# A two-layer graph kernel on one core: another order of transfers and of VectorE's work in the prologue

**Profiler page.** One profiled execution on the slowest core, in us unless ns is written; L12 is line 12 of the kernel. 1 busy time (PEld: TensorE's weight loads), 2 busy tenths in 40 slices (PEclk: granted clock), 3 DMA queues, 4 the chain that ended last, 5 costly groups with the idle time before them and its releaser, 6 DMA issues.

```text
span 2278.9 us, 45616 instructions
## 1 busy us (share of the span) xinstructions
PE 1967.9 (86%) x13766; PEld 1752.1 (77%) x13767; DVE 1691.0 (74%) x2666; ACT 1684.2 (74%) x5987; POOL 1622.7 (71%) x1689
## 2 busy tenths in 40 slices
PE   1447989989989989989989989989998989989987
PEld 1426878878778888878878878878887878878887
DVE  6976777777777777777777777777777777777773
ACT  3247778788688788788778778778778778778782
POOL 3677777777777777777777777777777777777720
PEclk8768999999999999999999999999999999999998
DMA  7745545545545555545555445455445455455420
GB/s 218 235 144 169 163 149 173 161 155 173 163 153 174 161 155 172 159 154 174 158 154 175 155 155 176 153 159 174 152 154 179 151 163 175 147 162 175 150 83 8
DMA packets 133194, 362.42 MB, mean 159 GB/s; under 512 B 34235, under 2 KB 70523, under 8 KB 123195
## 3 DMA queue, kind: packets, MB, share of 16 engines
q0 software_dynamic: 89136, 319.65, 44.7%
q1 hardware_dynamic: 36893, 35.57, 5.0%
q10 hardware_dynamic: 7120, 6.71, 0.9%
HBM read 378.79 MB, written 12.85 MB: 172 GB/s over the span
## 4 chain that ended last, share of the span: by engine, by line
POOL 47%; issue 21%; DVE 10%; ACT 9%; PE 7%; DMA 4%; SPq 0%; DVEq 0%; POOLq 0%; ACTq 0%
POOL rows L461 44%; ACT xneg L558 6%; DMA xblk<-in_edge,bnow 4%; PE pB L711 4%; POOL xblk L450 3%; ACT xown L572 2%; DVE part L1152 2%; DVE hot L1129 1%; PE pF L711 1%; PE acc L711 1%; DVE xblk L1147 1%; DVE st L959 1%; DVE zT L1021 1%; ACT zT L635 1%; DVE gio L1011 1%
## 5 line engine op out<-in xcount | busy, mean ns | idle before, releaser
L461 POOL DMA_INDIRECT rows<-hsplit,sidxT x1563 | 1489.4, 953 | 480.9 <-issue 468.7
L558 ACT ACTIVATE xneg<-xblk,neg 128x96 f32<-128x96 f32 x2940 | 840.8, 467 | 322.7 <-DMA xblk<-in_edge,bnow 237.4
L711 PEld LDWEIGHTS pB<-h1T,Wih 128*128 128x128 f32 x4704 | 588.7, 206 | 42.2 <-issue 31.4
L711 PE MATMUL pB<-h1T,Wih 128*128 128x128 f32 x4704 | 598.9, 290 | 17.6 <-issue 14.0
L711 PE MATMUL acc<-rows,hot 128*128 x1764 | 422.1, 385 | 44.2 <-DMA rows<-hsplit,sidxT 30.7
L572 ACT ACTIVATE xown<-xblk,mask 128x96 f32<-128x96 f32 x1470 | 409.1, 462 | 0.0
L1143 DVE TENSOR_REDUCE part<-xneg 128x96 f32<-128x2880 f32 x98 | 309.0, 3153 | 90.0 <-ACT xneg L558 79.2
L711 PEld LDWEIGHTS acc<-rows,hot 128*128 128x128 f16 x1764 | 241.0, 138 | 166.3 <-issue 58.1
L711 PE MATMUL pB<-featT,W1e 96*128 96x128 f32 x2352 | 281.5, 277 | 0.2 <-ACT featT L513 0.2
L711 PEld LDWEIGHTS pB<-featT,W1e 96*128 96x128 f32 x2352 | 277.1, 194 | 5.4 <-ACT featT L513 0.4
L604 ACT ACTIVATE gio<-pB,gb 128x128 f32<-128x128 f32 x588 | 171.5, 362 | 141.9 <-PE pB L711 141.6
(11 more groups left out here) (191 smaller groups left out, 1837.3 us busy)
## 6 DMA issues: line engine op xcount, KB each, us to landing
rows<-hsplit,sidxT POOLq DMA_INDIRECT x1563, 2.7
xa<-in_x SPq DMA_DIRECT2D x49, 128.0 KB, 2.6
xf<-in_x SPq DMA_DIRECT2D x49, 128.0 KB
out<-ob SPq DMA_DIRECT2D x49, 128.0 KB
rows<-in_x SPq DMA_DIRECT2D x6, 896.0 KB, 8.1
Wih<-in_wih SPq DMA_DIRECT2D x3, 1024.0 KB, 9.4
hsplit<-W1h ACTq DMA_DIRECT2D x2, 896.0 KB, 6.9
hsplit<-W ACTq DMA_DIRECT2D x2, 896.0 KB, 4.1
```

What stands on the lines that cost most here:

```text
L461: pool.indirect_dma_start(rows[:, (u * GR + j) % RC, :], None, hsplit, bass.IndirectOffsetOnAxis(ap=sidxT[:, u * GR + j:u * GR + j + 1], a ...
L558: last = nc.scalar.activation(xnegT[:, :, k], xblk[r][:, k, :], ACT.Identity, bias=neg[:, r, k:k + 1])
L711: return nc.tensor.matmul(o, l, r, start=a, stop=b)
```

**Timings so far.**

| what | value |
|---|---|
| median of 3 runs | 2278.9 us (2278.59 to 2279.18) |
| profiled execution, its own time | 2280.76 us |
| its span in the trace | 2278.9 us, granted TensorE clock 0.949 of full speed |
| busy: PE, DVE, ACT, POOL | 1967.9, 1691.0, 1684.2, 1622.7 us |
| POOL row gathers, L461 | 1563, mean 953 ns |
| POOL busy in 1000 to 1500 us of the span | 379.33 us in 397 instructions |
| chain that ended last | POOL 47%, issue 21%, DVE 10%, ACT 9%, PE 7%, DMA 4% |
| `norms` of two groups, DVE, without an interruption | from 23.62 to 26.7 us |
| `stats` of one group, DVE | 2.39 + 0.58 us |
| ReLU and upper half of one group, ACT | 3.55 + 1.70 us |
| `hsplit` stores, ACT queue, issue to landing | 4.0 to 6.9 us |
| `x` groups, SyncE queue, issue to landing | median 8.1 us |
| multiplication 128x2880 f32 (L1147), DVE | mean 3147 ns |

**Task.**

```python
h = maximum(layernorm(x), 0)                          # (6250, 256)
agg = segment_sum(h[src], dst)                        # 200000 rows of h are gathered
h1 = relu(agg @ W_rel + b_rel + h @ W_root)           # 512 wide
i, f, g, o = split(h1 @ W_ih.T + b_ih + b_hh, 4)
x = x + (sigmoid(o) * tanh(sigmoid(i) * tanh(g))) @ W_fc + b_fc
h = maximum(layernorm(x), 0)
out1, out2 = segment_sum(edge_attr, dst), segment_max(edge_attr, dst)   # empty segment: 0
out3 = out1 / maximum(cnt, 1)
x = x + h + relu(concat(h, out1, out2, out3, u[0]) @ W1 + b1) @ W2 + b2
```

**Modification.** The three transfers that fetch single words of `dst` (the last of each chunk, into `prev`) are issued behind those of `x`. VectorE instead of GpSimd makes the lower halves. The scales come in batches of two, two and three groups. The copies of the raw indices and the tables stand behind all scales.

```diff
--- before.py
+++ after.py
@@ -333,13 +333,6 @@
 
             ends = dst.rearrange("(k p) -> k p", p=P)[:, P - 1:P]
             by_chunk = ends[0:(NCB - 1) * P, :].rearrange("(b c) o -> c (b o)", c=P)
-            sp.dma_start(prev[1:P, 0:NCB - 1].bitcast(i32), by_chunk[0:P - 1, :],
-                         allow_slow_non_contiguous=True).then_inc(l_e, 16)
-            sp.dma_start(prev[0:1, 1:NCB].bitcast(i32), by_chunk[P - 1:P, :],
-                         allow_slow_non_contiguous=True).then_inc(l_e, 16)
-            sp.dma_start(prev[1:TAIL, NCB - 1:NCB].bitcast(i32), ends[(NCB - 1) * P:NCH - 1, :],
-                         allow_slow_non_contiguous=True).then_inc(l_e, 16)
-
             def load_x(g):
                 sp.dma_start(xg[g], x[g * LNG * P:(g + 1) * LNG * P, :].rearrange("(t p) d -> p t d", p=P)).then_inc(l_x[g], 16)
 
@@ -353,6 +346,12 @@
                              ).then_inc(l_d, 16)
             for g in range(2, NG):
                 load_x(g)
+            sp.dma_start(prev[1:P, 0:NCB - 1].bitcast(i32), by_chunk[0:P - 1, :],
+                         allow_slow_non_contiguous=True).then_inc(l_e, 16)
+            sp.dma_start(prev[0:1, 1:NCB].bitcast(i32), by_chunk[P - 1:P, :],
+                         allow_slow_non_contiguous=True).then_inc(l_e, 16)
+            sp.dma_start(prev[1:TAIL, NCB - 1:NCB].bitcast(i32), ends[(NCB - 1) * P:NCH - 1, :],
+                         allow_slow_non_contiguous=True).then_inc(l_e, 16)
             sp.dma_start(xa[:, :], x[0:P, :]).then_inc(xa_in, 16)
             sp.dma_start(xf[:, :], x[0:P, :]).then_inc(xf_in, 16)
 
@@ -427,11 +426,6 @@
             nc.gpsimd.iota(colS[:, :, :], [[1, P], [0, ST]], 0, 0, allow_small_or_imprecise_dtypes=True)
             nc.gpsimd.memset(dtab[:, NCH:NCH + 32], NPAD + P)
             nc.gpsimd.memset(x1f[:, (NCB - 1) * P:K * F], 0.0).then_inc(zeroed, 1)
-
-            for g in range(NG):
-                pool.wait_ge(ln_h, g + 1)
-                nc.gpsimd.tensor_tensor(hs[g % len(hs)][:, :, D:2 * D], hg[g % 3], hs[g % len(hs)][:, :, 0:D],
-                                        ALU.subtract).then_inc(ln_split, 1)
 
             h_written(pool)
             pool.wait_ge(sidx_ready, 1)
@@ -970,6 +964,11 @@
                 ts(rs_s[:, w], rs[:, w], HSCALE, None, ALU.mult)
                 ts(nm_s[:, w], nm[:, w], HSCALE, None, ALU.mult).then_inc(ln_stats, b - a)
 
+            def low_half(g):
+                dve.wait_ge(ln_h, g + 1)
+                tt(hs[g % len(hs)][:, :, D:2 * D], hg[g % 3], hs[g % len(hs)][:, :, 0:D], ALU.subtract
+                   ).then_inc(ln_split, 1)
+
             def raw_tables():
                 dve.wait_ge(l_c, 16 * 6)
                 tt(gb[:, :], gb[:, :], gb2[:, :], ALU.add)
@@ -1026,17 +1025,23 @@
                                ALU.mult, ALU.add)
                 last.then_inc(found_used, 1)
 
-            for g in range(NG):
-                stats(g)
-                if g == 1:
-                    norms(0, 2)
-                    raw_tables()
-                if g == 3:
-                    norms(2, 4)
-                    tables()
-                if g == 5:
-                    norms(4, 6)
-            norms(6, 7)
+            stats(0)
+            stats(1)
+            norms(0, 2)
+            stats(2)
+            stats(3)
+            norms(2, 4)
+            low_half(0)
+            low_half(1)
+            stats(4)
+            stats(5)
+            stats(6)
+            norms(4, 7)
+            raw_tables()
+            for g in range(2, 6):
+                low_half(g)
+            tables()
+            low_half(6)
             edges_of_blocks()
             placed = 0
             for b in range(NCB):
```

**Predicted.** GpSimd's gathers set the pace, and the first block gather, waiting for VectorE's `bnow`, sets the gain: 5 us (blocks reached earlier) plus 6.6 us (interference ended) move the end by about 11.6 us, to 2267.5 us, range 2262 to 2274.

**Outcome.** The kernel needs nearly the same time, 0.25% less.

| | before | with the change |
|---|---|---|
| median of 9 runs each, side by side | 2279.18 us (2276.16 to 2283.06) | 2273.79 us (2270.75 to 2277.78) |
| ratio, 95% interval | | 0.9975 (0.9965 to 0.9986) |
| span of the profiled execution, granted clock | 2278.9 us, 0.949 | 2269.0 us, 0.955 |

The kernel became 5.4 us faster (2279.18 - 2273.79), 0.25%, where about 11.4 us were forecast (2267.5 us, against the 2278.9 us known then). The profiled execution of after is the fastest of its nine, so the difference of the two spans, 9.9 us, says too much; the comparison of medians is the result.

What follows compares the result with a forecast made beforehand.

Steps and rivals of the forecast that it cites:

- the gate: GpSimd's first block gather, at 128.3 us before, waits for VectorE's `bnow`; this was to come 11.6 us earlier, near 116.7.
- what sets the end: GpSimd's 32 row gathers end at 109.4 us and wait for `bnow`; the end moves with it, by about 11.6 us.
- the start: VectorE begins near 7 us instead of 17.6; group 2 of x lands near 19; a lower half costs about 2 us.
- the interference: Two VectorE instructions in the blocks, slowed to 3.4 to 3.9 us while GpSimd subtracts, become short: 6.6 us gained.
- when VectorE reaches the blocks: After ScalarE's last three groups, the tables and the last lower half, VectorE goes on at 62.6 us, not 67.6: 5 us.
- The sum: On VectorE's chain to `bnow`, 5 us from reaching the blocks earlier and 6.6 us from ended interference: 11.6 us earlier.
- The first term: VectorE turns to the blocks at 62.6 us instead of 67.6: 5 us earlier.
- the second: Two block instructions of VectorE no longer slowed beside GpSimd's subtraction: 6.6 us less.
- The way to the other side: Lower halves add 14 us to VectorE and wait for ScalarE, single words delay both: blocks at 80 us, about 2285 us.
- A harm by the moved single words: Part of the way to the other side: the single words, now moving beside x and the stores, delay VectorE and ScalarE.
- two gates: GpSimd's train has the first row gather (83.4 us, to move 15.7 us earlier) and the first block gather (128.3, 11.6 earlier).

**Why the prediction was right about the gate and wrong about VectorE's way to it.**

**The main cause.** The kernel became 5.4 us faster because the 10.47 us in which the SyncE queue issued single words no longer stand ahead of x. With that move alone VectorE began 10.1 us earlier, waited 2.2 us for the second group of x, and the first block gather came 7.9 us earlier (128.30 to 120.38 us); the ratio was 0.9953 (0.9936 to 0.9971). The rest of the change took part of it back: with everything but that move, the block gather came 3.5 us later than before (131.78 us), ratio 1.001 (1.0000 to 1.0019). Both together moved it by 4.7 us. The granted TensorE clock does not explain the gain: with everything but that move it was 0.953 to 0.958, against 0.945 to 0.951 in the runs of before beside it, and the kernel was no faster.

**Right: what sets the end.** The prediction said that the end follows the first block gather, which waits for VectorE's `bnow`, and not the first row gather. With the change the row gathers began 9.6 us earlier, the block gather 4.7 us, and the time fell by 5.4. Starting the row gathers 9.35 us later moved the block gather by 1.4 us, and the time stayed below that of before (0.9988, 0.9978 to 0.9997). In six kernels the shift of the block gather lies within the interval of the time, and in the trace after the change the lead of 4.7 us over the one before was still there at the last of 98 block gathers (6.4 us).

**Nearly right: the start.** VectorE was to begin near 7 us and began at 7.35. A lower half was to cost VectorE 2 us and took 2.02. Group 2 of x was to land near 19, but VectorE waited for it until 20.43, 1.4 us more.

**Right, a little large: the interference.** Two instructions of VectorE's work on the blocks, 3.9 us each beside GpSimd's subtraction, were to shrink and give 6.6 us. They did (3.94 to 0.61 us; busy time of the 13 instructions 14.6 to 7.9 us), but VectorE, now quicker, waited 1.1 us for TensorE's products, so 5.7 us remained. The long instructions ended with the subtraction of GpSimd that ran beside them, in the kernel before:

```profile
...
63.77 3.59 POOL L433 TENSOR_TENSOR W1h<-Wih,W1h 128x1792 f16<-128x1792 f32 x1 [7.58 <-ACT W1h L513]
...
```

This one ended at 67.36 us, and VectorE's instruction of 63.96 us at 67.40 (63.96 + 3.44). The two in the blocks ended 0.4 us behind GpSimd's. The Trainium skill, in "SBUF — State Buffer", section "Who interferes with whom", says that a VectorE instruction with two inputs in SBUF, or in a mode with two ports, contends with GpSimd for a shared pair of ports, and that the lock is exclusive, so that the one blocks fully while the other holds the pair. By that rule these instructions wait for the end of the other and not in proportion, and the trace agrees (3.44 us for an instruction that takes 0.17 us elsewhere).

**Wrong: when VectorE reaches the blocks.** The prediction had ScalarE start group 4 at 44.3 us, as soon as its scales were there, and do three groups of 5.25 us to 60; the tables and the last lower half to 62.6 us; so VectorE was to reach the blocks 5 us earlier than before. It reached them at 68.6 us, 1.0 us later than before. Of the 6.0 us between 62.6 and 68.6 about 1.6 are the scales, which came at 45.9 us, mostly because group 2 of x landed late. The other 4.6 (less 0.2 in what follows) are a wait that the prediction didn't have: in ScalarE's program the store of group 2 stands ahead of group 4, and it waits for the lower half of group 2. GpSimd had made each half as soon as it could; on VectorE that half stood behind the statistics of groups 4 to 6, their scales and the copies of the raw indices, and was done at 49.95 us. ScalarE was idle from 42.6 to 50.5 us. With the stores put one group later, and nothing else, group 4 started at 46.14 us, the blocks at 64.28, the block gather at 119.31, and the ratio was 0.9951 (0.9934 to 0.9968). The blocks then came 1.7 us behind the forecast, about what the late scales are worth, so these two terms account for the miss. The last lower half, late by the same 6 us (done at 68.7 us instead of 62.6), is also why the first row gather came 9.6 us earlier and not the 15.7 of the prediction; but the row gathers do not set the end.

**The sum.** `bnow` was to come 5.0 + 6.6 = 11.6 us earlier; it came -1.03 + 5.72 = 4.7 us earlier. The first term had the wrong sign, the second was 0.9 us too large. The prediction let ScalarE's pace hide VectorE's 14 us of new work. Part of it did not hide: with the lower halves back on GpSimd, interference and all, the block gather came at 121.07 us, 2.55 us earlier than with the change, ratio 0.9969 (0.9958 to 0.9979); that interval overlaps the one of the change, so the sign rests on the traces.

**The way to the other side** that the prediction named, lower halves that wait in VectorE's order and delay both engines, is the one that acted, but smaller: it reckoned with VectorE at the blocks at 80 us, and it was there at 68.6. That is 8.9 us later than with the transfers alone (59.66 us). The way from there to the block gather was 5.7 us shorter, without the interference, so 3.2 us of the block gather were lost (120.38 with the transfers alone, 123.62 with all). A harm by the moved single words, which the same way named, is not seen: with them alone moved, the blocks came 7.9 us earlier than before.

**Open.** Moving the transfers alone has a median of 2270.15 us (four runs) and the change 2273.79, in two comparisons whose intervals overlap; that the change would be the slower of the two rests on the block gather in the traces. Where raw copies and tables stand was not varied alone: with the transfers moved and the halves on GpSimd, the new order (of the scales' batches too) had the block gather at 121.07 us and the old one at 120.38. In the new order VectorE waited 5.88 us for TensorE between the raw copies and the tables, and in the old one it did not wait there.

**What to carry to other kernels.**

When work moves to an engine that runs a fixed program, ask who waits for its results and in whose program order that wait stands: an idle engine (ScalarE, 7.9 us) can wait for a store that comes early in its program and is needed late. Look at the order of a transfer queue first: taking 10 us of issue time, for words needed at 68 us, from ahead of the first load gave more by itself (7.9 us of the block gather) than the whole change (4.7 us), and in its trace VectorE did not wait for the words when it read them at 59.7 us. And when a prologue has two gates, price each; the earlier row gathers (9.6 us) bought nothing that the block gather (4.7 us) didn't allow.

**What the runs showed of the hardware that was not expected.**

- The issue of one 6 KB transfer of single words kept the SyncE queue for 10.47 and 10.89 us at the head of the queue, and for 16.9 to 18.6 us behind x and the indices in the five kernels that have it there. A transfer of 16 KB in the same queue took 4.98 us of issue in one order and 8.00 in the other. The Trainium skill, in "DMA: Bandwidth & Descriptors", section "Rules for kernel authors", says that a transfer whose last dimension is not contiguous becomes one descriptor for each element; the length of the issue here fits that, though no run varied the number of words.
- Not all of VectorE's work waits for GpSimd's subtraction. In the kernel with the early x, the new order and the lower halves on GpSimd, first VectorE, then GpSimd (7 statistics instructions are one row):

```profile
...
23.57 2.38 DVE L958 BATCH_NORM_STATS2 st<-rows 128x6 f32<-128x256 f32 x7
...
57.37 0.69 DVE L988 CAST sidxT<-acc 128x512 uint32<-128x512 f32 x1 [5.88 <-PE pT L722]
...
```

```profile
...
23.94 3.58 POOL L432 TENSOR_TENSOR W1h<-Wih,W1h 128x1792 f16<-128x1792 f32 x1 [15.13 <-ACT W1h L512]
...
54.74 3.59 POOL L432 TENSOR_TENSOR W1h<-Wih,W1h 128x1792 f16<-128x1792 f32 x1 [6.80 <-ACT W1h L512]
59.91 3.58 POOL L432 TENSOR_TENSOR W<-Wih,W 128x1792 f16<-128x1792 f32 x1 [1.58 <-ACT W L512]
...
```

  The statistics at 23.57 ran beside the subtraction of 23.94 to 27.52 and took 2.38 us, as they do without it, and the copy out of PSUM (the memory that TensorE writes) at 57.37, within the subtraction of 54.74 to 58.33, took 0.69 us against 0.68 alone. The conversion at 61.17 us, from SBUF, took 2.35 us where it takes 0.16 alone, and ended with the subtraction (61.17 + 2.35 = 63.52; 59.91 + 3.58 = 63.49).
